# Transposed up and Q/K projections between the down matmuls, and attention run one expert ahead, in a vision tower on 8 cores

## The chip, the cores and the metric

One Trainium2 chip, 8 cores, the same program on each; every core takes 2 of the 16 images (72 tokens). The metric is device microseconds of the slowest core. TensorE is PE here, VectorE DVE, ScalarE ACT, GpSimd POOL, and SP is the engine whose queue issues most DMAs.

## The reference

A small vision tower in fp32 on 36 tokens of width 256 per image: patch embedding; layer 0 with linear attention, an FFN and a mixture of 18 small experts; layer 1 with softmax attention (the reference lays it out so that the image axis is attended over) and, last, four whole encoder layers as experts, all of which are computed. The change is in that last part:

```python
def _encoder_layer(x, iw, ib, ow, ob, l1w, l1b, l2w, l2b, n1w, n1b, n2w, n2b):
    qkv = x @ iw.T + ib
    q, k, v = jnp.split(qkv, 3, axis=-1)              # 16 heads of 16
    ...
    attn = jax.nn.softmax(scores, axis=-1)
    o = jnp.einsum('bhqk,bhkd->bhqd', attn, v).transpose(0, 2, 1, 3).reshape(b, s, d)
    o = o @ ow.T + ob
    x = _layernorm(x + o, n1w, n1b)
    ff = jax.nn.relu(x @ l1w.T + l1b) @ l2w.T + l2b   # 256 -> 1024 -> 256
    return _layernorm(x + ff, n2w, n2b)
gate_logits = x.mean(axis=1) @ gate_w.T + gate_b
_, top_idx = jax.lax.top_k(gate_logits, K)            # K = 2 of 4
...
return jnp.einsum('be,ebsd->bsd', gate_weights * mask, expert_outs)
```

## The kernel before

The program is written per engine, with semaphores by hand: each engine works through its own list in order, and a wait on one instruction holds back all that is behind it on that engine. Weights come from HBM in one sequence of large DMAs on SP, and stay in SBUF. The 72 tokens of a core are one tile; activations stand either as tokens x features (72 partitions) or transposed, features x tokens (128 partitions x 72, in blocks of 128 features).

The order of PE's work in the last part is written out. For each expert e:

- `project_qk`: tokens stationary (72 columns), 512 columns of weights moving, into one PSUM bank; ACT copies the bank to SBUF (`copy_qk`, L1156), PE transposes Q and K in four steps (`transpose_qk`, L539). DVE spreads the transposed K over the heads (`keys`, L1450), ACT adds the bias to Q (`queries`, L1123).
- `project_v` (L532): 256 columns, for experts 1 to 3. ACT copies the tile to SBUF (`copy_v`, L1163), SP issues six DMAs that write three copies of it for each image (L453), and DVE masks the copies by head (`values`, L1441). Expert 0's values are made directly, by two projections of stacked tokens (L821).
- `scores` (L852), DVE's `shift_scores`, ACT's `exponentials`, six transposes (`transpose_probs`, L862), ACT's copies (`probs_t`, L1132 and L1136), and `probs_values` (L877), which needs the masked values. DVE divides by the sums (`normalise_out`, L1471), PE transposes the output (L884), and `project_out` (L896) follows.
- the first norm: DVE's statistics, POOL's root (L465), z; PE transposes z (`transpose_z1`, L539) and ACT makes x1 (`affine1`, L1149).
- `up` (L912): x1 stationary, 512 columns of weights moving, two banks; ACT copies both (`up_copy`, L1167), PE transposes eight blocks (`transpose_up`), and DVE (L1478) and ACT (L1173) take four relus each. `down` (L929): eight matmuls with the hidden block stationary and 256 columns of weights moving.
- the second norm and `accumulate` (L1519), where the gated experts are summed.

In the loop over the experts PE does for expert e: up, then `transpose_probs` and `probs_values` of expert e+1, then the downs of e, among which stand `transpose_out`, `project_qk` of e+2, `project_out` and `project_v` of e+2 (`finish_attention`). Q and K of the next experts share three PSUM banks in turn, so each expert's are projected in its own round. The MoE of layer 0 (L684 and L702) has another pattern: there a 128x128 block of up weights is stationary, 72 token columns move, the result is transposed already, and one down matmul stands behind every up.

Of the kernel before, what the change touches and what calls it, by code (L numbers as in the profile page):

```python
# [168 lines left out]
def build_tower(nc, patches, weights, biases, rows, residuals, router, gate, be2, constants, out):  # L169
# [4 lines left out]
    with ExitStack() as ctx:  # L174
# [35 lines left out]
        ut = sb("ut", [T, FF])  # L210
# [49 lines left out]
        kx = part(P, C, HB, T)  # L260
# [22 lines left out]
        def late_part(*shape, partitions=T):  # L283
# [10 lines left out]
        x1_b = late_part(D)  # L294
# [8 lines left out]
        qt = sb("qt", [P, C, PADDED])  # L303
        mx = sb("mx", [PADDED, HEADS])
        on = sb("on", [PADDED, D])
# [47 lines left out]
        first_k_full, first_k_copied = sem("first_k_full"), sem("first_k_copied")  # L353
        eqk_full, eqk_copied, ev_full, ev_ready = (sem(n) for n in ("eqk_full", "eqk_copied", "ev_full", "ev_ready"))
        ev_copied, ev_dma = sem("ev_copied"), sem("ev_dma")
        eqk_t_full, q_ready, k_ready = sem("eqk_t_full"), sem("q_ready"), sem("k_ready")
# [5 lines left out]
        eup_full, eup_copied, eup_t_full, relu_act, relu_dve = (  # L362
            sem(n) for n in ("eup_full", "eup_copied", "eup_t_full", "relu_act", "relu_dve"))
# [17 lines left out]
        def qk_banks(e):  # L381

            return (f_bank[1], f_bank[0], f_bank[2]) if e == 1 else (a_bank[0], a_bank[1], a_bank[3])

        def up_banks(e):

            if e + 1 < EXPERTS:
                return f_bank[0:2], (f_bank[2], f_bank[0])
            return (a_bank[0], a_bank[2]), (f_bank[2], a_bank[1])
# [31 lines left out]
        rstd_of_norm = [1, 3, 4, 5, 6]  # L421

# [36 lines left out]
        def _(pool):  # L459
# [45 lines left out]
            root()  # L505
            for e in range(EXPERTS):


                pool.wait_ge(z1_ready, e + 1)
                nc.gpsimd.tensor_tensor(x1_b, z[:], gain1[:, e], ALU.mult).then_inc(x1_gained, 1)  # L510
                pool.wait_ge(x1_gained, e + 1)
                pool.wait_ge(bias1_ready, 1)
                nc.gpsimd.tensor_tensor(x1_b, x1_b, bias1[:, e], ALU.add).then_inc(x1_b_ready, 1)
# [4 lines left out]
                if e + 1 < EXPERTS:  # L518
                    root()
                root(1)  # L520

        @block.tensor
        def _(pe):
# [304 lines left out]
            def project_v(e):  # L828

                project(a_bank[2][0:T, 0:D], xt, f"e{e}_qkv", 3 * D, slice(2 * D, 3 * D)).then_inc(ev_full, 1)  # L830

            def transpose_qk(e):
                pe.wait_ge(eqk_copied, e + 1)
                _, q_t, k_t = qk_banks(e)
                transpose_tokens(k_t, qk[:, D:]).then_inc(eqk_t_full, 1)
                transpose_tokens(q_t, qk).then_inc(eqk_t_full, 1)

            def scores(e):
# [3 lines left out]
                else:  # L842

                    pe.wait_ge(attn_taken, e)

                pe.wait_ge(k_ready, C * (e + 1))
                for c in range(C):
                    pe.wait_ge(q_ready, C * e + c + 1)
                    for i in range(IMG):
                        for b in range(2):  # L850
                            r = slice(P // 2 * b, P // 2 * (b + 1))
                            last = nc.tensor.matmul(s_bank[ROW * i:ROW * (i + 1), b, HB * TOK * c:HB * TOK * (c + 1)],  # L852
                                                    qt[r, c, TOK * i:TOK * i + ROW], kx[r, c, :, toks_of[i]],
# [4 lines left out]
            def transpose_probs(e):  # L858
                pe.wait_ge(exp_ready, e + 1)
                for g, n in enumerate(STACKS):  # L860
# [6 lines left out]
            def probs_values(e):  # L867
                pe.wait_ge(ev_ready, e + 1)
                if e == 1:
# [11 lines left out]
            def transpose_out(e):  # L881
                pe.wait_ge(o_ready, IMG * (e + 1))
                for c in range(C):
                    last = nc.tensor.transpose(a_bank[3][:, PADDED * c:PADDED * (c + 1)], on[:, P * c:P * (c + 1)],  # L884
# [3 lines left out]
            def project_out(e):  # L888
                wait_weight(f"e{e}_out")
                o, last = a_bank[4][0:T, 0:D], e == EXPERTS - 1  # L890
                if last:

                    nc.tensor.matmul(o, ident(tokens, T), x_ob[:, e], start=True, stop=False)
# [733 lines left out]
```

## Time and profile before

| | |
|---|---|
| median of 3 runs | 145.26 us (144.93 to 148.56) |
| profiled execution, time | 145.12 us |
| its span, slowest core (core 6) | 142.8 us (the cores: 141.3 to 142.8) |
| PE busy | 131.4 us, 92% |
| PE weight loads (PEld) | 93.4 us, 65% |
| DVE / ACT / POOL busy | 75.1 / 44.8 / 29.3 us |
| read from HBM | 24.79 MB, nearly all by 86 us |

The span lies inside the profiled time; what the time has more (2.3 us) is ahead of the first and behind the last instruction. Busy time of PE takes in the drain of each matmul, and matmuls overlap, so a full PE says little; the timeline, in which each row has its start, tells how far apart groups of matmuls are. An fp32 matmul stands as two records in it, a transpose as one.

### The profile page before, as it was taken

What the parts mean: (1) busy time and instruction counts of PE and PEld (TensorE: products, weight loads), DVE (VectorE), ACT (ScalarE), POOL (GpSimd) and SP (SyncE); (2) the same over time, 40 slices, a digit from 0 to 9 for tenths busy, and PEclk for the clock granted to TensorE, in tenths of its full rate; (3) what the DMA queues carried; (4) which work ended last, traced back from release to release, by engine and by line L of the source; (5) the groups of instructions that cost most, each with busy time, mean ns of one, the idle gap of its engine ahead of it and who ended that gap; (6) DMA issues with size and microseconds to landing.
All of it is one profiled execution on the core that took longest, in us unless ns stands there. A gap on an engine that the chain in (4) does not pass through costs nothing.

```text
span 142.8 us, 2661 instructions; the slowest of 8 cores (141.3 to 142.8 us)
## 1 busy us (share of the span) xinstructions
PE 131.4 (92%) x1025; PEld 93.4 (65%) x1025; DVE 75.1 (53%) x210; ACT 44.8 (31%) x119; POOL 29.3 (21%) x47
## 2 busy tenths in 40 slices
PE   7999788999999998899998988899999999999980
PEld 7886467888898866698896744328564764653440
DVE  0003463402554667395927579754279759935513
ACT  3001720645441140211001254346154532812320
POOL 8101200100100001138208100510018015201701
PEclk9999999999999999999999999999999999999999
DMA  3999999999999999999999960100011001000000
GB/s 84 214 283 312 333 294 328 313 340 314 314 329 330 289 207 164 206 385 366 281 338 308 345 264 39 45 17 0 0 33 36 0 21 41 0 5 0 0 0 21
DMA packets 7245, 25.69 MB, mean 180 GB/s; under 512 B 1317, under 2 KB 2553, under 8 KB 5881
## 3 DMA queue, kind: packets, MB, share of 16 engines
q1 hardware_dynamic: 6944, 25.25, 58.1%
q10 hardware_dynamic: 290, 0.28, 0.6%
q8 instruction: 8, 0.13, 0.4%
q14 instruction: 3, 0.02, 0.1%
HBM read 24.79 MB, written 0.07 MB: 174 GB/s over the span
## 4 chain that ended last, share of the span: by engine, by line
PE 63%; DVE 16%; issue 9%; DMA 5%; POOL 4%; ACT 1%; POOLq 0%; SPq 0%; DVEq 0%; ACTq 0%
PE a_bank L532 5%; PE f_bank L684 5%; PE f_bank L532 5%; DMA w<-in_weights 5%; PE f_bank L912 5%; PE f_bank L545 5%; PE f_bank L929 4%; DVE h L1341 3%; POOL rstd L465 2%; PE a_bank L702 2%; PE a_bank L651 2%; PE s_bank L896 2%; PE a_bank L877 2%; DVE stats L1232 2%; PE f_bank L644 2%
## 5 line engine op out<-in xcount | busy, mean ns | idle before, releaser
L465 POOL TENSOR_TENSOR rstd<-var_eps,minus_half 72x1 f32<-72x1 f32 x14 | 8.2, 588 | 102.0 <-DVE var_eps L1234 92.3
L545 PE MATMUL f_bank<-zeros 128*128 128x128 f32 x118 | 17.8, 306 | 1.3 <-DVE zeros L1269 1.1
L545 PEld LDWEIGHTS f_bank<-zeros 128*128 128x128 f32 x118 | 16.5, 217 | 2.5 <-DVE zeros L1269 1.1
L929 PE MATMUL f_bank<-w,hid 128*72 128x256 f32 x64 | 15.5, 382 | 0.0
L532 PE MATMUL a_bank<-w,xt 128*72 128x256 f32 (+1 forms) x36 | 11.0, 428 | 0.5 <-ACT xt L1077 0.5
L912 PE MATMUL f_bank<-w,x 128*72 128x512 f32 x24 | 11.0, 597 | 0.2 <-ACT x L1149 0.2
L929 PEld LDWEIGHTS f_bank<-w,hid 128*72 128x72 f32 x64 | 8.6, 143 | 3.8
L684 PEld LDWEIGHTS f_bank<-xt,w 128*128 128x128 f32 x72 | 9.8, 191 | 1.1
L684 PE MATMUL f_bank<-xt,w 128*128 128x72 f32 x72 | 9.5, 268 | 0.0
L1232 DVE BATCH_NORM_STATS2 stats<-a_bank 72x6 f32<-72x256 f32 x3 | 1.3, 428 | 12.5 <-PE a_bank L651 7.6
L532 PEld LDWEIGHTS a_bank<-w,xt 128*72 128x72 f32 x36 | 4.8, 143 | 3.5 <-issue 1.8
L912 PEld LDWEIGHTS f_bank<-w,x 128*72 128x72 f32 x24 | 3.1, 142 | 5.9 <-issue 5.0
L1044 ACT ACTIVATE z<-centred,rstd 72x128 f32<-72x128 f32 x5 | 2.0, 401 | 14.8 <-POOL rstd L465 14.8
L1272 DVE BATCH_NORM_STATS2 stats<-a_bank 72x6 f32<-72x256 f32 x1 | 0.4, 428 | 11.7 <-PE a_bank L585 11.7
L1149 ACT ACTIVATE x<-f_bank,bias 128x72 f32<-128x72 f32 x8 | 2.9, 407 | 10.4 <-PE f_bank L539 10.4
L702 PE MATMUL a_bank<-w,scratch 128*72 128x256 f32 x20 | 5.8, 380 | 0.0
L532 PE MATMUL f_bank<-w,xt 128*72 128x256 f32 (+1 forms) x16 | 4.9, 438 | 0.9 <-DVE xt L1251 0.6
L1341 DVE SCALAR_TENSOR_TENSOR h<-a_bank,gates,h 72x256 f32<-72x256 f32 x8 | 3.8, 480 | 3.0 <-PE a_bank L702 2.5
L1091 ACT ACTIVATE scratch<-f_bank 128x144 f32<-128x144 f32 x9 | 2.5, 290 | 8.3 <-PE f_bank L684 8.3
L1128 ACT ACTIVATE scratch<-scratch 100x576 f32<-100x576 f32 x4 | 2.7, 680 | 7.0 <-DVE scratch L1459 7.0
L1478 DVE TENSOR_SCALAR hid<-f_bank,bias 128x72 f32<-128x72 f32 x16 | 3.6, 285 | 2.3 <-PE f_bank L539 2.3
L1488 DVE TENSOR_TENSOR w<-s_bank,w 72x256 f32<-72x256 f32 x3 | 1.3, 420 | 5.8 <-PE s_bank L896 5.8
(249 smaller groups left out, 257.2 us busy)
## 6 DMA issues: line engine op xcount, KB each, us to landing
w<-in_weights SPq DMA_DIRECT2D x10, 1024.0 KB, 26.4
w<-in_weights SPq DMA_DIRECT2D x6, 768.0 KB, 24.7
w<-in_weights SPq DMA_DIRECT2D x8, 512.0 KB, 18.4
w<-in_weights SPq DMA_DIRECT2D x12, 256.0 KB, 18.0
w<-in_residuals SPq DMA_DIRECT2D x1, 1440.0 KB
w<-w SPq DMA_DIRECT2D x18, 36.0 KB
scratch<-in_patches ACTq DMA_DIRECT2D x1, 216.0 KB, 5.4
kc<-in_constants SPq DMA_DIRECT2D x1, 211.0 KB, 9.9
```

Source lines behind the costliest of these rows:

```text
L465: nc.gpsimd.tensor_tensor(rstd[:, n:n + 1], var_eps[:, n:n + 1], minus_half[:], ALU.pow).then_inc(rstd_ready, 1)
L532: last = nc.tensor.matmul(o, lhs[:, k], weight(name, k, n, cols), start=start and k == 0, stop=stop and k == kn - 1)
L545: nc.tensor.matmul(o[:, 0:P], zeros[:], zeros[:], start=True, stop=True)
L644: last = nc.tensor.matmul(ffn_bank[j % len(ffn_bank)][:, 0:T], weight("l0_up", k, FF, slice(P * j, P * (j + 1))), xt[:, k], start=k == 0, ...
L684: last = nc.tensor.matmul(f_bank[e // 2 % 3][:, T * (e % 2):T * (e % 2 + 1)], weight(f"moe_up{g}", k, n * P, slice(P * j, P * (j + 1))), x ...
L702: product = nc.tensor.matmul(total if r < 0 else routed_place(r), act_t[:, e], weight(f"moe_down{g}", j, D, slice(0, D)), start=r >= 0, st ...
L912: product = nc.tensor.matmul(up_banks(e)[0][b][0:T, :], x1[:, k], weight(f"e{e}_up", k, FF, slice(BANK * b, BANK * (b + 1))), start=k == 0 ...
L929: product = nc.tensor.matmul(o, hid[:, k], weight(f"e{e}_down", k, D, slice(0, D)), start=k == 0 and not last, stop=k == FB - 1)
L1149: a.activation(x1[:, c], features(f_bank[2], c), ACT.Identity, scale=bc(f"e{e}_g1", c), bias=bc(f"e{e}_be1", c)).then_inc(x1_ready, 1)
L1232: step(v.bn_stats(stats[:], src))
L1341: v.scalar_tensor_tensor(h[:], routed_place(r), gates[:, r:r + 1], h[:], ALU.mult, ALU.add).then_inc(residual_ready if r == ROUTED - 1 els ...
L1478: v.tensor_scalar(hid[:, j], up_banks(e)[1][0][:, T * j:T * (j + 1)], bc(f"e{e}_b1", j), 0.0, ALU.add, ALU.max).then_inc(relu_dve, 1)
```

## The change

Up, Q and K are projected the other way round: a 128x128 block of the weights is stationary, the 72 tokens move, and the result is transposed as it comes; the copies and the transposes by PE go. `up(e, j)` makes one block of 128 hidden features in one of two PSUM banks, ACT makes all eight relus of an expert, and `down(e, j)` follows two blocks behind, across the round's end. Q and K of experts 1 to 3 are projected around expert 0's attention, ACT copies K with its bias to SBUF, and POOL spreads it over the heads (`keys` on POOL); DVE does so for expert 0 alone. Each round now begins with `probs_values` of the next expert, and its scores run a further expert ahead. The bias product of the gate moves into round 0, and `h` and `x_ob` are added by DVE and not by PE. The three copies of the values for each image, their six DMAs and SP's list are as before.

```diff
@@ POOL
+            def keys(e):
+                pool.wait_ge(k_copied, e)
+                for c in range(C):
+                    nc.gpsimd.tensor_tensor(kx[e][:, c], kt[:, e, c].unsqueeze(1).to_broadcast([P, HB, T]),
+                                            kc[:, K_HALF:K_STACK].unsqueeze(2).to_broadcast([P, HB, T]), ALU.mult
+                                            ).then_inc(k_ready, 1)
...
+            keys(1)
+            root()
+            keys(2)
+            residual1(0)
+            keys(3)
+            gain2_gate(0)
+            root()
+            residual1(1)
+            gain2_gate(1)
...
@@ PE
-            def project_qk(e):
+            def project_qk(e, first=0, stop=2 * C):
                 wait_weight(f"e{e}_qkv")
-                project(qk_banks(e)[0][0:T, :], xt, f"e{e}_qkv", 3 * D, slice(0, 2 * D)).then_inc(eqk_full, 1)
+                for j in range(first, stop):
+                    is_q, c = divmod(j, C)
+                    o = [k_place, q_place][is_q](e)[:, T * c:T * (c + 1)]
+                    f = D * (1 - is_q) + P * c
+                    for k in range(C):
+                        last = nc.tensor.matmul(o, weight(f"e{e}_qkv", k, 3 * D, slice(f, f + P)), xt[:, k],
+                                                start=k == 0, stop=k == C - 1)
+                    if c == C - 1:
+                        last.then_inc([ek_full, eq_full][is_q], 1)
...
             def scores(e):
...
-                    pe.wait_ge(attn_taken, e)
+                    pe.wait_ge(scores_in, e)
+                if e == 2:
+                    pe.wait_ge(k_copied, 3)
+                    pe.wait_ge(q_ready, C * EXPERTS)
...
+            def up(e, j):
                 wait_weight(f"e{e}_up")
+                if FB * e + j >= 2:
+                    pe.wait_ge(relu_ready, FB * e + j - 1)
...
+                for k in range(C):
+                    pe.wait_ge(x1_ready, C * e + k + 1)
+                    product = nc.tensor.matmul(up_place(j), weight(f"e{e}_up", k, FF, slice(P * j, P * (j + 1))), x1[:, k],
+                                               start=k == 0, stop=k == C - 1)
+                product.then_inc(eup_full, 1)
+            def down(e, j):
...
+                pe.wait_ge(relu_ready, FB * e + j + 1)
+                product = nc.tensor.matmul(o, hid[:, j], weight(f"e{e}_down", j, D, slice(0, D)),
+                                           start=j == 0 and not last, stop=j == FB - 1)
...
+            project_qk(0)
+            project_first_v(0)
...
             scores(0)
+            project_qk(1)
             project_first_v(1)
             transpose_probs(0)
+            project_qk(2, 0, 1)
             probs_values(0)
+            scores(1)
+            project_qk(2, 1, 2)
             transpose_out(0)
             project_v(1)
             project_out(0)
+            project_qk(2, 2, 4)
+            pe.wait_ge(scores_in, 2)
+            project_qk(3, 0, 1)
+            transpose_probs(1)
+            project_qk(3, 1, 3)
             transpose_z1(0)
+            project_qk(3, 3, 4)
             for e in range(EXPERTS):
                 n = e + 1
+                if n < EXPERTS:
+                    probs_values(n)
                 up(e, 0)
+                if e:
+                    down(e - 1, FB - 2)
+                up(e, 1)
+                if e:
+                    down(e - 1, FB - 1)
+                if n + 1 < EXPERTS:
+                    scores(n + 1)
+                up(e, 2)
+                if n < EXPERTS:
+                    transpose_out(n)
+                down(e, 0)
+                up(e, 3)
+                down(e, 1)
+                if n + 1 < EXPERTS:
+                    project_v(n + 1)
+                if n < EXPERTS:
+                    project_out(n)
+                up(e, 4)
+                down(e, 2)
                 if e == 0:
+                    gates_transposed()
+                up(e, 5)
+                down(e, 3)
+                if e == 0:
+                    gated_bias()
+                up(e, 6)
+                down(e, 4)
+                if n + 1 < EXPERTS:
+                    transpose_probs(n + 1)
+                up(e, 7)
+                down(e, 5)
                 if n < EXPERTS:
+                    transpose_z1(n)
+            for j in range(FB - 2, FB):
+                down(EXPERTS - 1, j)
@@ ACT, from the loop on
             for e in range(EXPERTS):
                 n = e + 1
+                relu(e, 0)
+                if e == 0:
+                    keys(3)
+                relu(e, 1)
+                if e == 0:
+                    queries(3)
+                relu(e, 2)
                 if n < EXPERTS:
+                    outputs_t(n)
+                relu(e, 3)
+                if n + 1 < EXPERTS:
+                    exponentials(n + 1)
+                    copy_v(n + 1)
+                relu(e, 4)
...
+                relu(e, 5)
+                relu(e, 6)
+                if n + 1 < EXPERTS:
+                    probs_t(n + 1)
+                relu(e, 7)
                 if n < EXPERTS:
+                    affine1(n)
@@ DVE, the loop
             for e in range(EXPERTS):
                 n = e + 1
                 if n < EXPERTS:
                     normalise_out(n)
+                if e:
+                    ffn_norm(e - 1)
+                else:
+                    keep = select(...)
...
                 if n + 1 < EXPERTS:
                     shift_scores(n + 1)
+                if e:
+                    accumulate(e - 1)
+                if n < EXPERTS:
+                    attn_norm(n)
+                    attn_normalised(n)
+                if e == 0:
+                    dve.wait_ge(base_full, 1)
+                    v.tensor_tensor(acc[:], a_bank[2][0:T, 0:D], h[:], ALU.add).then_inc(base_ready, 1)
+                if n + 1 < EXPERTS:
+                    values(n + 1)
+                    sums(n + 1)
+            ffn_norm(EXPERTS - 1)
+            accumulate(EXPERTS - 1)
```

## Rows read from the trace of the kernel before

**Rows 1.** The page, 40 slices: granted TensorE clock in tenths.

```profile
PEclk9999999999999999999999999999999999999999
```

**Rows 2.** Busy time by windows: us, engines, PEclk, DMA share, GB/s.

```profile
76.62:138.67 62.05, 59.79 (x415) 33.52 (x415) 39.25 (x107) 24.03 (x70) 15.19 (x23) 1.00 0.17 58
138.67:142.80 4.13, 0.00 (x0) 0.00 (x0) 1.63 (x5) 0.00 (x0) 0.55 (x1) 0.93 0.06 18
```

**Rows 3.** PE timeline in the MoE: start us, us, engine, line, operands.

```profile
37.66 3.33 PE L684 MATMUL f_bank<-xt,w 128*128 128x72 f32 x28
40.82 0.60 PE L702 MATMUL a_bank<-w,scratch 128*72 128x256 f32 x2
41.25 0.56 PE L684 MATMUL f_bank<-xt,w 128*128 128x72 f32 x4
41.65 0.60 PE L702 MATMUL a_bank<-w,scratch 128*72 128x256 f32 x2
42.09 0.56 PE L684 MATMUL f_bank<-xt,w 128*128 128x72 f32 x4
```

**Rows 4.** Timeline of PE, the round of expert 1.

```profile
106.59 3.64 PE L912 MATMUL f_bank<-w,x 128*72 128x512 f32 x8
110.07 0.68 PE L862 MATMUL a_bank<-kc,scratch 100*108 100x100 f32 x6
110.59 0.80 PE L539 MATMUL f_bank<-kc,ut 72*128 72x72 f32 x8
111.60 0.67 PE L877 MATMUL a_bank<-scratch 108*36 108x48 f32 x24 [0.22 <-DVE scratch L1441]
112.21 1.51 PE L929 MATMUL f_bank<-w,hid 128*72 128x256 f32 x6
113.56 0.34 PE L884 MATMUL s_bank<-kc,on 100*128 100x100 f32 x2
113.73 1.03 PE L532 MATMUL a_bank<-w,xt 128*72 128x256 f32 x4
114.60 1.03 PE L896 MATMUL s_bank<-w,ot 128*72 128x256 f32 x4
...
118.44 0.72 PE L852 MATMUL s_bank<-scratch,qt 64*64 64x144 f32 x16
119.11 3.64 PE L912 MATMUL f_bank<-w,x 128*72 128x512 f32 x8
```

**Rows 5.** Timeline of SP, expert 3's value copies; waits of SP's queue.

```profile
115.20 4.51 SPq L453 DMA_DIRECT2D w<-w  x6
...
SPq L174 <- DMA out<-acc: 1.3, 1, 1.3
```

**Rows 6.** Timeline of DVE (output 0, mask 3) and ACT (value copy 3).

```profile
85.56 0.88 DVE L1471 TENSOR_TENSOR on<-a_bank,mx 36x256 f32<-36x256 f32 x2 [0.86 <-PE a_bank L877]
...
123.03 0.69 DVE L1441 TENSOR_TENSOR scratch<-w,kc 108x512 f32<-108x512 f32 x1
...
114.80 0.38 ACT L1163 ACTIVATE w<-a_bank 72x256 f32<-72x256 f32 x1 [0.33 <-PE a_bank L532]
```

**Rows 7.** ACT groups by line: count | busy us, mean ns | idle.

```profile
L1173 ACT ACTIVATE hid<-f_bank,bias 128x72 f32<-128x72 f32 x12 | 2.9, 323 | 0.0
```

**Rows 8.** POOL groups by line and form.

```profile
L513 POOL TENSOR_TENSOR w<-w 72x256 f32<-72x256 f32 x4 | 3.0, 740 | 0.3
...
L490 POOL TENSOR_TENSOR scratch<-scratch,w 128x768 f32<-128x768 f32 x1 | 1.8, 1807 | 3.4 <-DVE scratch L1371 3.4
```

**Rows 9.** Timeline of DVE: two accumulations.

```profile
108.95 0.81 DVE L1519 SCALAR_TENSOR_TENSOR acc<-xe,rstd,acc 72x256 f32<-72x256 f32 x1
...
140.19 0.48 DVE L1519 SCALAR_TENSOR_TENSOR acc<-xe,rstd,acc 72x256 f32<-72x256 f32 x1 [0.26 <-POOL rstd L465]
```

**Rows 10.** Timeline of PE: matmuls on zeros, at the start and later.

```profile
1.06 4.92 PE L545 MATMUL f_bank<-zeros 128*128 128x128 f32 x22 [1.06 <-DVE zeros L1269]
...
24.24 2.17 PE L545 MATMUL f_bank<-zeros 128*128 128x128 f32 x18
```

More of the change, by code:

```diff
@@ L259, in build_tower @@
         xt3 = part(P, C * IMG, STACK, TOK)
-        kx = part(P, C, HB, T)
+        kx = [part(P, C, HB, T) for _ in range(EXPERTS - 1)]
         v_stack = part(STACK * TOK, IMG, D)
@@ L293, in build_tower @@
         x_ob = early_part(EXPERTS, D)
-        x1_b = late_part(D)
+        x1_b = [late_part(D) for _ in range(2)]
+        kx.append(late_part(C, HB, T, partitions=P))
+        kt = late_part(EXPERTS, C, T, partitions=P)
         attn_sum = late_part(D)
@@ L889, in project_out @@
                 wait_weight(f"e{e}_out")
-                o, last = a_bank[4][0:T, 0:D], e == EXPERTS - 1
-                if last:
-                    nc.tensor.matmul(o, ident(tokens, T), x_ob[:, e], start=True, stop=False)
+                o = a_bank[0][0:T, 0:D]
                 for k in range(C):
@@ L896, in project_out @@
                     product = nc.tensor.matmul(o, ot[:, k], weight(f"e{e}_out", k, D, slice(0, D)),
[L897 removed]
+                                               start=k == 0, stop=k == C - 1)
                 product.then_inc(attn_full, 1)
             def transpose_z1(e):
+                if e + 1 < EXPERTS:
+                    pe.wait_ge(p_t_ready, 2 * (e + 1) + 1)
                 pe.wait_ge(z1_ready, e + 1)
[L902 removed]
@@ L904, in up @@
-            def up(e, b, first=0, stop=C):
+                transpose_tokens(a_bank[0], z).then_inc(z1_t_full, 1)
+            def up(e, j):
                 wait_weight(f"e{e}_up")
-                if b and 0 < e < EXPERTS - 1:
-                    pe.wait_ge(ffn_taken, e)
-                for k in range(first, stop):
-                    pe.wait_ge(x1_ready, C * e + k + 1)
-                    product = nc.tensor.matmul(up_banks(e)[0][b][0:T, :], x1[:, k],
-                                               weight(f"e{e}_up", k, FF, slice(BANK * b, BANK * (b + 1))),
-                                               start=k == 0, stop=k == C - 1)
-                if stop == C:
-                    product.then_inc(eup_full, 1)
@@ L918, in transpose_up @@
-            def transpose_up(e, b):
-                pe.wait_ge(eup_copied, 2 * e + b + 1)
-                transpose_tokens(up_banks(e)[1][b], ut[:, BANK * b:], FB // 2).then_inc(eup_t_full, 1)
-            def down(e, first, stop):
-                wait_weight(f"e{e}_down")
-                o, last = f_bank[1][0:T, 0:D], e == EXPERTS - 1
-                for k in range(first, stop):
-                    pe.wait_ge([relu_dve, relu_act][k // (FB // 2)], FB // 2 * e + k % (FB // 2) + 1)
-                    product = nc.tensor.matmul(o, hid[:, k], weight(f"e{e}_down", k, D, slice(0, D)),
-                                               start=k == 0 and not last, stop=k == FB - 1)
-                if stop == FB:
-                    product.then_inc(ffn_full, 1)
@@ new lines, in gates_transposed, with gated_bias @@
+            def gates_transposed():
+                pe.wait_ge(ev_copied, 2)
+                pe.wait_ge(gate_ready, 1)
+                nc.tensor.transpose(a_bank[2][0:EXPERTS, 0:T], gw[:], ident(tokens, T)).then_inc(gate_t_full, 1)
+            def gated_bias():
+                pe.wait_ge(gates_dma, 16 * 3)
+                pe.wait_ge(gate_t_ready, 1)
+                nc.tensor.matmul(a_bank[2][0:T, 0:D], gw_t[:], be2_rows[:], start=True, stop=True).then_inc(base_full, 1)
+            project_qk(0)
@@ L1122, in queries, with keys @@
                 for c in range(C):
-                    a.activation(qt[:, c, 0:T], features(qk_banks(e)[1], c), ACT.Identity, bias=bc(f"e{e}_bq", c)
+                    a.activation(qt[:, e, c, 0:T], features(q_place(e), c), ACT.Identity, bias=bc(f"e{e}_bq", c)
                                  ).then_inc(q_ready, 1)
+            def keys(e):
+                act_e.wait_ge(eq_full, e + 1)
+                for c in range(C):
+                    k = a.activation(kt[:, e, c], features(k_place(e), c), ACT.Identity, bias=bc(f"e{e}_bk", c))
+                k.then_inc(k_copied, 1)
             def exponentials(e):
```

288 lines of the change are left out of this document (101 added, 187 removed).

## The prediction, made before the changed kernel had run

> **What bounds the kernel now.** I read the page first, for the slices: the TensorE clock is granted in full in each [rows 1], so durations of one stretch can be used in another. Then the windows: the stretch that the change touches, from expert 0's first matmul to the last down matmul, is 62.05 us, with PE busy 59.8 of it, and 4.13 us without PE follow (the last norm and the output DMA) [rows 2]. Last the timeline of PE, for the pace: busy time takes in the drain of each matmul, so I take the distance from one row's start to the next. Expert 1's round lasts from 106.59 to 119.11, 12.5 us, nearly all of it PE work in order [rows 4]. So PE's queue sets the end, and two things can move it: less work on PE, or less standing of PE for another engine.
>
> **Work on PE.** Every fp32 matmul is two records. The old up of one expert is 8 records in 3.48 us (106.59 to 110.07), its eight transposes some 0.55 (110.59 to 111.60 less a wait), and eight down matmuls 0.43 each [rows 4]. The new up is 16 matmuls with a 128x128 block of weights stationary and 72 columns moving, laid between the downs. The MoE stage already runs this very pattern: four such records take 0.40 us (41.25 to 41.65) and the down after them 0.44 (41.65 to 42.09), 0.83 a pair; alone, 28 of them take 3.16 us, 0.113 each [rows 3]. So up and down cost 8 x 0.83 = 6.6 us an expert in place of 7.5. Q and K: four records of 512 columns, 1.74 us at the old up's pace, and four transposes, 0.3, become 16 records of 0.113, 1.81. Two residual matmuls on the identity (0.43 each) go. In all 4 x 0.9 + 4 x 0.23 + 0.86 = 5.4 us less, if each saving is full; I use 4.9, with 0.45 for each pair of ups that follow one another without a down. That would be the gain if nothing new made PE wait.
>
> **What waits.** Each value tile of experts 1 to 3 goes a long way: `project_v`, ScalarE's copy (L1163), six DMAs on SP (L453), the mask on DVE (L1441), `probs_values`. The rows: expert 3's projection ends where the next matmul starts, 114.60; the copy runs from 114.80 for 0.38; the six issues from 115.20 take 4.51 us, one after the other; a DMA lands about 1.3 us after its issue ended (the output's), so 121.0; the mask takes 0.69 [rows 5, 6]. With 0.1 of handing over that is 7.2 us from the projection's end to `probs_values`. I use 7.3. Before, more PE work than that lay between: the mask began at 123.03, 8.4 us after the projection, and DVE's own order set that [rows 6]. The change leaves copy, DMAs and mask as they are, and shortens what lies between. `project_v(n+1)` now stands behind the second down of a round, and `probs_values(n+1)` is the first step of the next round. Between them PE has `project_out` 0.87, three pairs 2.5, six transposes 0.52, a pair 0.83 and z's transposes 0.13: 4.85 us [rows 3, 4]; in round 0 the gate's transpose and bias make it 5.35. So PE stands 2.45 and 1.95 us, with all its queue behind it.
>
> **The sum, as a walk along PE.** Ahead of value projection 1, DVE normalised output 0 from 85.56 for 0.88 us, having stood 0.86 for PE [rows 6]; two transposes (0.17) and the projection (0.87) followed, to 87.6. In the new order the second value tile of expert 0 comes 1.0 us later, since expert 1's Q and K go ahead of it on PE; DVE's stand covers 0.86 of that, so the end is between 87.6 and 87.8, and I take 87.6.
> - `probs_values(1)`: 87.6 + 7.3 = 94.9. Ahead of it PE has 4.2 us (0.87, twelve Q/K matmuls of 0.226, 0.52, 0.13), so it stands 3.1.
> - To the end of projection 2: `probs_values` 0.61 to 0.66; then a new wait, since `scores(2)` writes over expert 3's Q and K, which ScalarE empties between the first two relus: 0.45 + 0.2 + 1.7 (relu, two keys, relu, two queries: six ScalarE instructions of this size, which take 0.24 back to back and 0.32 alone [rows 7], 1.45 to 1.94) + 0.1 = 2.45, of which PE stands 1.55; scores 0.66 (118.44 to 119.11), up 0.45, transposes 0.17, down 0.43, pair 0.83, projection 0.87: 6.5 us, at 101.4.
> - `probs_values(2)` at 101.4 + 7.3 = 108.7; projection 3 ends 0.66 + 1.66 + 0.66 + 0.57 + 1.26 + 0.87 = 5.7 later, 114.4; `probs_values(3)` at 121.7.
> - From there 0.66, the rest of round 2 7.8 (eight ups of 0.40, eight downs of 0.43, `project_out` 0.87, transposes 0.17 and 0.13), 0.8 for x1 (z transposed, a ScalarE step, and no other work to cover it), and the last round's 8 ups and 10 downs with the 0.43 bias, 8.0: 17.3, at 139.0.
> - The tail's 4.13 stays [rows 2]: 143.1, against a span of 142.8.
>
> That is 0.3 us longer: the 4.9 saved, and the old stands (about 4.7, what is left of 62.05), come back as stands of 3.1, 1.55, 1.95, 2.45 and 0.8, 9.9 us. The profiled execution took 145.12 and the median of the runs is 145.26: **145.5 us**.
>
> **Costs put at nothing.** ScalarE gives up eight copies of 512 columns and takes 16 more relus (0.32 each [rows 7]): even, and a relu has 1.26 us until up j+2 wants its bank. DVE loses its relus and three experts' keys. POOL gains six key products of 128x288, which no row shows: between 0.74 (72x256) and 1.81 us (128x768) [rows 8]; I take 0.8, nearest in columns. At that `scores(1)` waits no longer for them than for ScalarE's queries; at 1.8 projection 1 comes some 1.5 us later. SP issues the same 18 copies. Extra waits on PE's up steps are met long before they are read. Below nothing: hand-overs may be 0.1 shorter at ten places, 1 us.
>
> Keys on POOL run beside DVE. An accumulation took 0.81 us while POOL worked and 0.48 without [rows 9], so 0.33 for each meeting; in round 0 these hide in the 0.5 us that the copy of projection 2 leaves. The Trainium skill (SBUF — State Buffer, Who interferes with whom) calls it an exclusive lock between a two-input DVE instruction and a GpSimd instruction that reads SBUF; by that rule a meeting costs up to the other's whole length, and the result would be up to 1 us later. The trace agrees in sign.
>
> **Rivals.**
> *The copies do not bind* (faster). For it: PE's stream has no other large stand; if `probs_values` found its values ready, the three stands of 7.5 us go, and 145.5 - 7.5 = 138.0. Against it: six issues in 4.51 us are in the trace, on the same queue with the same instructions. It decides at a way of 4.85 us instead of 7.3. Each 1 us off it would bring 3.
> *The clock falls in a stand* (slower). The place is the 3.1 us ahead of `probs_values(1)`, again ahead of `probs_values(3)`; the old stage never stood over 0.6. What a fall costs: the first 22 matmuls on zeros took 4.92 us, 0.22 each, where 18 later ones took 2.17, 0.12 each [rows 10]; so some 4.6 us ran at half rate before full speed, 2.3 us lost. One fall gives 147.8, two 150.1. Against it: after the last matmul the mean granted clock of 4.13 us is still 0.93 [rows 2], so with 0.5 as the lower level (1.2 GHz) it was low for 0.14 of them, and fell only 3.5 us after PE had stopped. It decides where a stand reaches that; 3.1 is close, and the slowest of eight cores counts. The Trainium skill (TensorE: Matmul & The Clock Gate, Why this matters for your kernels) warns of idle gaps between bursts of matmuls in this sense; it adds no number to the above.
> *The block loads do not hide*: a pair would cost 4 x 0.113 + 0.43 = 0.88. Some 25 pairs lie on the walk: 1.2 us more, 146.7.
>
> **Chances and range.** The forecast with the hidden loads' rival: 0.65; its own range is 144.0 (hand-overs, an earlier projection 1) to 148.0 (loads, POOL at its upper price). Copies that do not bind, in part or whole: 0.17, of which most lies below 142.4. A clock that falls: 0.18, two thirds of it above 148.2. About 2% (142.4 to 148.2) is what can be told from no change here. Reaching to one fall and to copies somewhat shorter, the range is 143.0 to 149.2, and leaves out 0.2. Faster by over 2%: 0.16; within: 0.64; slower: 0.20.
>
> **What would show it.** In the changed profile: PE idle ahead of `probs_values`, two to three us, three times, released by DVE's mask; that mask released by the copies' DMAs, its start some 6 us after ScalarE's copy; one more stand of 1.5 us ahead of `scores(2)`, released by ScalarE; an up and down pair at 0.83; granted clock 1.0 throughout. I am wrong if PE runs from round to round without standing, or if value copies land sooner than 5.9 us after the copy.

## The result, and the profile after

The changed kernel takes **152.5 us** (median; 151.8 to 153.0) where the kernel before took 145.1 in the same session: ratio **1.052 [1.050, 1.054]**, 7.4 us slower. The forecast was 145.5 in a range of 143.0 to 149.2. In one run further down, of 153.8 us, all four cores of one die had a low clock for much longer than the others (0.88 to 0.91 in the mean); nothing is concluded from it.

The profiled execution took 151.82 us, its slowest core (core 3) 149.8. On the page, two rows against [rows 1]:

```profile
PE   7996979999999988999999992889959985998980
PEclk9999999999999999999999999555999996599998
```

The clock, full in every slice before, is down to about half in three slices and again in two later ones. The timeline of PE on core 3 shows what stands ahead of them (start us, us, engine, line, operands; in brackets the idle time before and who ended it):

```profile
90.98 0.32 PE L569 MATMUL a_bank<-kc,z 72*128 72x72 f32 x2 [0.81 <-DVE z L1516]
...
93.88 1.09 PE L919 MATMUL a_bank<-scratch 108*36 108x48 f32 x24 [2.14 <-DVE scratch L1471]
94.90 1.98 PE L960 MATMUL f_bank<-x,w 128*128 128x72 f32 x8
97.88 1.24 PE L890 MATMUL s_bank<-scratch,qt 64*64 64x144 f32 x16 [0.99 <-ACT qt L1160]
...
111.92 0.67 PE L919 MATMUL a_bank<-scratch 108*36 108x48 f32 x24 [1.69 <-DVE scratch L1471]
...
117.84 1.03 PE L935 MATMUL a_bank<-w,ot 128*72 128x256 f32 x4
...
119.10 0.60 PE L977 MATMUL f_bank<-w,hid 128*72 128x256 f32 x2
119.53 0.56 PE L960 MATMUL f_bank<-x,w 128*128 128x72 f32 x4
119.93 0.60 PE L977 MATMUL f_bank<-w,hid 128*72 128x256 f32 x2
...
125.20 1.10 PE L919 MATMUL a_bank<-scratch 108*36 108x48 f32 x24 [2.34 <-DVE scratch L1471]
...
127.14 1.06 PE L977 MATMUL f_bank<-w,hid 128*72 128x256 f32 x2
...
128.76 1.06 PE L977 MATMUL f_bank<-w,hid 128*72 128x256 f32 x2
...
137.42 0.66 PE L960 MATMUL f_bank<-x,w 128*128 128x72 f32 x4 [0.60 <-ACT x L1193]
```

PE stands (it waits, its next step ready in its list) three times for about two us ahead of `probs_values` (L919), released by DVE's mask, and once ahead of `scores(2)` (L890), released by ScalarE: the stands of the forecast, at its places. Part of the first one, 0.81 us, comes earlier, ahead of z's transposes (L569). The same rows show the clock: `probs_values` takes 0.67 us at 111.92, and 1.09 at 93.88 and 1.10 at 125.20. The windows of core 3 from 76.62 us on, cut near where the granted clock changes (us, busy time of PE, PEld, DVE, ACT, POOL, then PEclk, DMA share, GB/s):

```profile
76.62:93.92 17.30, 14.05 (x152) 12.12 (x153) 11.03 (x23) 6.88 (x22) 5.80 (x9) 1.00 0.53 192
93.92:104.20 10.28, 9.29 (x66) 7.48 (x67) 4.98 (x14) 3.25 (x11) 1.92 (x3) 0.50 0.00 0
104.20:124.60 20.40, 16.98 (x147) 13.11 (x145) 9.64 (x25) 8.63 (x26) 5.67 (x9) 1.00 0.08 24
124.60:131.50 6.90, 6.30 (x44) 5.48 (x45) 3.84 (x10) 1.50 (x5) 0.29 (x1) 0.51 0.00 0
131.50:145.63 14.13, 13.53 (x91) 10.99 (x89) 4.13 (x13) 4.92 (x15) 3.71 (x6) 1.00 0.01 2
```

0.50 is 1.2 GHz. From the first stands on it stays there for 10.2 us and from the last for 6.8; PE is busy for 9.29 + 6.30 = 15.6 us of them, with work that takes about half of that at the full clock (a down and an up take 1.62 us from 127.14 to 128.76, and 0.83 from 119.10 to 119.93). All eight cores fell at the first stands, for 6.8 or 10.2 us, six of them again near 125 us, and one (core 0) also near 111 us, for 3.4. Last, the way of expert 3's values, on ACT, SP and DVE, against [rows 5, 6]:

```profile
118.04 0.38 ACT L1201 ACTIVATE w<-a_bank 72x256 f32<-72x256 f32 x1
...
118.44 4.64 SPq L460 DMA_DIRECT2D w<-w  x6
...
124.45 0.69 DVE L1471 TENSOR_TENSOR scratch<-w,kc 108x512 f32<-108x512 f32 x1 [3.21 <-DMA w<-w]
```

From the projection's end (117.84, where the next row starts) to `probs_values` (125.20) it is 7.36 us; 7.3 was used.

### The profile page after: what moved, and what is told of

Read it like the earlier page. It is cut to its first block, busy times and chain, and to the rows that moved or that the text cites. A ratio compares the mean times of both kernels' runs of the same rounds, so it can differ in the third digit from the quotient of the medians.

```text
span 149.8 us, 2882 instructions; the slowest of 8 cores (146.0 to 149.8 us)
## 1 busy us (share of the span) xinstructions
PE 132.2 (88%) x1113; PEld 109.9 (73%) x1113; DVE 70.5 (47%) x189; ACT 46.0 (31%) x128; POOL 33.2 (22%) x53
## 4 chain that ended last, share of the span: by engine, by line
PE 66%; DVE 11%; SPq 8%; issue 6%; DMA 4%; ACT 2%; POOL 2%; POOLq 0%; DVEq 0%
PE f_bank L575 8%; SPq L460 8%; PE f_bank L960 8%; PE f_bank L977 6%; PE f_bank L714 5%; PE a_bank L562 4%; DMA w<-w 4%; PE f_bank L562 3%; DVE h L1371 3%; PE a_bank L732 2%; PE a_bank L681 2%; PE a_bank L919 2%; DVE scratch L1471 2%; PE a_bank L603 2%; PE f_bank L674 2%
## 5 line engine op out<-in xcount | busy, mean ns | idle before, releaser
L960 PEld LDWEIGHTS f_bank<-x,w 128*128 128x128 f32 x128 | 21.6, 222 | 4.7 <-issue 2.4
L960 PE MATMUL f_bank<-x,w 128*128 128x72 f32 x128 | 21.7, 301 | 0.6 <-ACT x L1193 0.6
L1205 ACT ACTIVATE hid<-f_bank,bias 128x72 f32<-128x72 f32 x32 | 10.3, 322 | 30.8 <-PE f_bank L960 30.7
L919 PE MATMUL a_bank<-scratch 108*36 108x48 f32 (+1 forms) x96 | 3.5, 238 | 6.2 <-DVE scratch L1471 6.2
L919 PEld LDWEIGHTS a_bank<-scratch 108*36 108x36 f32 (+1 forms) x96 | 3.1, 142 | 6.8 <-DVE scratch L1471 6.8
L562 PE MATMUL a_bank<-w,xt 128*72 128x256 f32 x24 | 6.9, 416 | 0.5 <-ACT xt L1114 0.5
L977 PEld LDWEIGHTS f_bank<-w,hid 128*72 128x72 f32 x48 | 5.9, 165 | 0.0
L1471 DVE TENSOR_TENSOR scratch<-w,kc 108x512 f32<-108x512 f32 x3 | 2.1, 692 | 7.6 <-DMA w<-w 7.6
L562 PEld LDWEIGHTS a_bank<-w,xt 128*72 128x72 f32 x24 | 3.6, 159 | 2.5 <-issue 1.4
L1508 DVE TENSOR_TENSOR w<-a_bank,w 72x256 f32<-72x256 f32 x4 | 1.7, 421 | 7.0 <-PE a_bank L935 7.0
```

Of the source, the lines that this page charges most:

```text
L562: last = nc.tensor.matmul(o, lhs[:, k], weight(name, k, n, cols), start=start and k == 0, stop=stop and k == kn - 1)
L919: last = nc.tensor.matmul(a_bank[2][rows_of[i], f], pt[0:n * TOK, g, rows_of[i]], v_stack[0:n * TOK, i, f], start=True, stop=True)
L960: product = nc.tensor.matmul(up_place(j), weight(f"e{e}_up", k, FF, slice(P * j, P * (j + 1))), x1[:, k], start=k == 0, stop=k == C - 1)
L977: product = nc.tensor.matmul(o, hid[:, j], weight(f"e{e}_down", j, D, slice(0, D)), start=j == 0 and not last, stop=j == FB - 1)
L1205: a.activation(hid[:, j], up_place(j), ACT.Relu, bias=bc(f"e{e}_b1", j)).then_inc(relu_ready, 1)
L1471: v.tensor_tensor(v_stack[:], copies, kc[0:m, K_STACK:K_IMAGE].unsqueeze(1).to_broadcast([m, IMG, D]), ALU.mult).then_inc(ev_ready, 1)
```

## The experiments

Theory: the walk of the forecast is right in its work and its stands, and what came on top is the clock, which falls (from 1.0 to 0.5) in those stands or just behind them. Rival: the new stream of narrow matmuls lets the clock fall by itself, stand or none. Each kernel is the changed one with the edit shown, except where the kernel before is named. The kernel before took 144.9 us in each of these sessions.

### Zeros in the stands

```diff
# fill: n matmuls of zeros; the waits for a free bank ahead of each are left out here
+            fill(f_bank[0], 2)
             transpose_z1(0)
...
+                fill(f_bank[0], [8, 7, 9][e])
                 probs_values(n)
...
+                    fill(a_bank[3], 5)
                     scores(2)
```

> The changed kernel, with matmuls of zeros laid into the places where TensorE stands: 2 ahead of z's transposes of output 0, 8 ahead of probs_values(1), 5 ahead of scores(2), 7 and 9 ahead of probs_values(2) and (3). Nothing else changes, and the waits stay. Theory (a stand lets the clock fall, and the half rate behind it is what the change loses beyond the forecast): the granted clock stays at 1.0 from the first matmul of expert 0 to the last down on every core, projection to probs_values still takes about 7 us, and the time is about 145.5 us (144 to 147). Rival (the new stream of narrow matmuls of 72 columns lets the clock fall by itself, stand or none): the clock still falls to 0.5 near 94 us and again later, and the time stays at 151 to 153 us.

Measured: **145.38 us** (145.31 to 145.49), ratio 1.0035 [1.0022, 1.0048]. PE on core 3 around the first stands, and the window of the stage:

```profile
90.71 0.66 PE L984 MATMUL f_bank<-zeros 128*128 128x128 f32 x4
91.68 0.32 PE L569 MATMUL a_bank<-kc,z 72*128 72x72 f32 x2 [0.32 <-DVE z L1531]
...
92.28 2.00 PE L984 MATMUL f_bank<-zeros 128*128 128x128 f32 x16
94.57 0.67 PE L919 MATMUL a_bank<-scratch 108*36 108x48 f32 x24 [0.30 <-DVE scratch L1486]
95.17 1.11 PE L960 MATMUL f_bank<-x,w 128*128 128x72 f32 x8
96.12 1.33 PE L984 MATMUL s_bank<-zeros 128*128 128x128 f32 x10
97.47 0.72 PE L890 MATMUL s_bank<-scratch,qt 64*64 64x144 f32 x16
```

```profile
76.62:139.20 62.58, 60.89 (x564) 51.11 (x562) 34.20 (x86) 24.85 (x79) 18.08 (x28) 1.00 0.14 52
```

The zeros do nothing but keep PE at work while it would stand; the waits and their lengths stay. The clock is 1.00 throughout, on all eight cores, and 7.1 us are gone. The rival is out: the narrow stream is the same in both kernels. What is left is the time that the forecast's sum gave.

### Zeros in some of the stands

```diff
# late: only ahead of probs_values(2), (3)
+                fill(f_bank[0], [0, 7, 9][e])
...
# early: only the 2, 8 and 5 of the first round
```

> The changed kernel with matmuls of zeros only ahead of probs_values(2) and (3); the stands of 0.8, 2.1 and 1.0 us of the first round stay empty. Theory (each fall has its stand, and the price is what the low stretch holds): the clock falls near 94 us on every core, for 6.8 to 10.2 us, and nowhere later before the end; half of 6.8 to 10.2 us of TensorE's work is lost, so 145.4 + 3.4 to 5.1 = 148.8 to 150.5 us. Rival (once it has fallen, the narrow stream lets it fall again without a stand): low again behind 111 us, and 151 us or more.

Measured: **149.4 us** (149.1 to 151.4), ratio 1.030 [1.027, 1.033]. All eight cores fell once, near 95 us, for 6.8 or 10.2 us, and none again before the end. As the theory had it. Core 3, from its fall on:

```profile
95.28:105.52 10.24, 9.25 (x45) 6.88 (x45) 4.76 (x14) 3.61 (x12) 1.90 (x3) 0.50 0.00 0
105.52:143.19 37.67, 36.93 (x309) 30.26 (x307) 17.62 (x46) 14.46 (x45) 9.66 (x15) 1.00 0.04 13
```

> The changed kernel with matmuls of zeros in the stands of the first round alone (2, 8 and 5 of them); the stands of 1.7 and 2.3 us ahead of probs_values(2) and (3) stay empty. Theory (stand by stand): the clock holds until 112 us, then falls on some cores behind the 1.7 us stand and on most behind the 2.3 us one, for 3.4 to 6.8 us each; the slowest core decides, 145.4 + 3.4 = 148.8 us (147.1 to 150.5). Rival (only the stands of the first round, three in a row, bring it down): 145.4 us, clock 1.0.

Measured: **149.96 us** (149.3 to 150.2), ratio 1.034 [1.030, 1.038]. This is in the theory's range. Two cores fell behind the stand of 1.3 to 1.4 us ahead of `probs_values(2)`, all eight in or behind the one of 2.1 to 2.2 ahead of `probs_values(3)`, for 3.4 or 6.8 us. Core 0, timeline of PE and windows:

```profile
118.29 0.29 PE L569 MATMUL a_bank<-kc,z 72*128 72x72 f32 x2
120.69 0.67 PE L919 MATMUL a_bank<-scratch 108*36 108x48 f32 x24 [2.12 <-DVE scratch L1483]
121.30 0.67 PE L960 MATMUL f_bank<-x,w 128*128 128x72 f32 x4
121.80 0.90 PE L977 MATMUL f_bank<-w,hid 128*72 128x256 f32 x2
122.49 0.97 PE L960 MATMUL f_bank<-x,w 128*128 128x72 f32 x4
```

```profile
95.00:121.96 26.96, 23.49 (x225) 18.74 (x225) 16.08 (x42) 11.61 (x37) 7.58 (x12) 1.00 0.06 18
121.96:125.37 3.41, 3.41 (x16) 2.94 (x14) 1.46 (x5) 0.90 (x3) 0.00 (x0) 0.50 0.00 0
```

This is the row to learn from. PE stood from 118.58 to 120.69, took up its work at full speed (0.50 us from one row's start to the next up to 121.80), and the clock fell at 121.96, when it had worked for 1.3 us. The fall came 3.4 us after the stand had begun, though the stand was over after 2.1. That delay is not a fixed one either. On core 1 the clock fell at 121.26, 1.7 us after PE had stopped and still inside the stand, and the first row behind the stand already ran slow:

```profile
121.73 1.10 PE L919 MATMUL a_bank<-scratch 108*36 108x48 f32 x24 [2.20 <-DVE scratch L1483]
```

### A stand in the kernel before

```diff
# kernel before
-        "norm4": 8}
+        "norm4": 0}
```

> The kernel before, without the matmuls of zeros that it runs under norm 4, ahead of the MoE's first matmuls, so that TensorE stands there about 2 to 3 us; nothing else changes. Theory (a stand of about 2 us is enough for a fall, whatever follows): the granted clock falls to 0.5 in or behind that stand, for some 7 us as in the changed kernel, with real matmuls at half rate in it: 2 to 3.5 us longer than before, 147 to 148.6 us. Rival (the old stream after a stand of this length keeps its clock, and the fall needs the new stream): the clock stays at 1.0 there and the time at 145.1 us.

Measured: **146.9 us** (146.4 to 147.6), ratio 1.014 [1.010, 1.018]. On core 0 PE stands 1.93 us, and in the window behind it the clock is at 0.50 on core 0 and at 1.00 on core 3, which stood as long:

```profile
75.59 0.28 PE L560 MATMUL a_bank<-kc,z 72*128 72x72 f32 x1 [1.93 <-DVE z L1245]
```

```profile
76.03:79.44 3.41, 3.14 (x8) 1.83 (x9) 1.75 (x6) 0.11 (x1) 2.66 (x4) 0.50 0.98 326
...
76.03:79.44 3.41, 3.34 (x22) 2.43 (x22) 2.41 (x7) 0.91 (x3) 2.35 (x4) 1.00 0.96 338
```

Three of eight cores fell, for 3.4 or 6.8 us. So the old stream falls too, as the theory had it; that a stand of this length is enough on every core was wrong, and the time lies just below what was expected.

### Values without copies

```diff
-            project_v(1)
...
+            project_stacked_v(1, 0)   # as expert 0's: 108 stacked tokens, two images
+            project_stacked_v(1, 1)
...
-                if n + 1 < EXPERTS:
-                    project_v(n + 1)
...
                     transpose_probs(n + 1)
+                    project_stacked_v(n + 1, 0)
+                    project_stacked_v(n + 1, 1)
# and no copy on ScalarE, no DMAs on SP; DVE's mask reads the bank
```

> The changed kernel, with the values of experts 1 to 3 projected straight from the stacked tokens, as those of expert 0 are, so that ScalarE's copy of the values and the six DMAs of each expert are gone. TensorE does about 1 us more of projection per expert. Theory (the way over the copies makes the stands ahead of probs_values, and they make the clock fall): the three stands of 2.1, 1.7 and 2.3 us shrink to under 0.5, 6 us of stand for 3 us of work; with a clock of 1.0 that gives about 142 us (140.5 to 143.5). One stand of about 1 us ahead of scores(2) is left. First rival (another wait stands right behind the copies, DVE's mask itself or the gates): the stands stay above 1 us, and the time is 144 us or more. Second rival (the narrow stream lets the clock fall): low clock for 7 us or more, 146 to 149 us.

Measured: **144.8 us** in the median, with runs of 143.5, 144.7, 144.9 and 153.8. The stands ahead of `probs_values` are gone; the one ahead of `scores(2)` is left:

```profile
93.61 1.11 PE L957 MATMUL f_bank<-x,w 128*128 128x72 f32 x8
95.92 1.24 PE L887 MATMUL s_bank<-scratch,qt 64*64 64x144 f32 x16 [1.20 <-ACT qt L1158]
```

In the profiled execution the clock fell in that 1.2 us on cores 0 and 5 alone: their spans are 142.6 and 143.0 us, the other six 138.4 to 139.8. Where it held, the theory's 142 us was about right (138.4 to 139.8 with some 2 us around the span). The metric takes the slowest core, and so the time lies above the theory's range. The second rival is not borne out by it: the clock fell in a stand, and the same stream kept it on six cores.

The next kernel takes that stand away too:

```diff
             affine1(0)
+            keys(3)
+            queries(3)
             for e in range(EXPERTS):
                 relu(e, 0)
-                if e == 0:
-                    keys(3)
                 relu(e, 1)
-                if e == 0:
-                    queries(3)
```

> As the kernel with values straight from the stacked tokens, and ScalarE also empties keys(3) and queries(3) ahead of its first two relus in place of among them. Theory (scores(2) waits for these two, as the walk said): its stand of 1 us goes, while the first relu comes about 1 us later, which up has banks to cover; 0.5 to 1 us faster than the kernel without this step, about 141 us. Rival (the stand moves to up j+2 of round 0, which waits for the relu, or the slot was free anyway): the same time as without, within 0.3 us.

Measured: **140.38 us** (140.0 to 141.1), ratio 0.969 [0.966, 0.973]. The clock stays up on all eight cores, and between 87 us and the end of PE (134.2) core 3 stands once for more than 0.3:

```profile
125.98 0.65 PE L957 MATMUL f_bank<-x,w 128*128 128x72 f32 x4 [0.59 <-ACT x L1191]
```

Same work, two ScalarE steps earlier: 4.4 us in the medians, far more than the 1.2 of the stand itself. The 0.5 to 1 us that had been expected counted the stand and left out the clock.

### A shorter way

```diff
-                for i in range(IMG):
-                    for s in range(STACK):
+                for i, s in [(0, 0), (0, 1), (0, 2), (1, 0)]:
                         sp.dma_start(v_copies[...], v_tok[toks_of[i]])
...
                 a.activation(v_tok, a_bank[2][0:T, 0:D], ACT.Copy)
+                for i, s in [(1, 1), (1, 2)]:
+                    act_e.dma_start(v_copies[...], v_tok[toks_of[i]])
```

> The changed kernel, with two of the six copies of each value tile issued by ScalarE behind its own copy, in place of SP; SP issues four. Theory (the way of 7.2 us is set by six issues of 0.75 one after the other): the way is 1.5 us shorter, so the stands ahead of probs_values(1), (2), (3) are 0.65, 0.2 and 0.85 us in place of 2.1, 1.7 and 2.3; 4.4 us of stand go, which at a clock of 1.0 is 145.4 - 4.4 = 141 us; with the clock low for 3.4 or 6.8 us on some core, 142.7 to 144.4. First rival (issue time is not what sets it: two queues at once share what moves the bytes): the stands stay within 0.4 us of the old ones, and the time is above 150. Second rival (ScalarE, 1.5 us later with relu 4 of each round, makes up 6 stand): the stands move there, 1 us in each of two rounds.

Measured: **145.3 us** in the median (143.7 to 148.2, too far apart for a verdict), above the 142.7 to 144.4 that the theory gave it with a low clock. Expert 3's copies on SP and ACT and the mask on DVE, core 3:

```profile
115.15 3.00 SPq L459 DMA_DIRECT2D w<-w  x4
...
115.15 1.51 ACTq L1204 DMA_DIRECT2D w<-w  x2
...
119.51 0.69 DVE L1474 TENSOR_TENSOR scratch<-w,kc 108x512 f32<-108x512 f32 x1 [1.56 <-DMA w<-w]
```

From the first issue to the mask it is 4.36 us where the changed kernel took 6.01 (118.44 to 124.45): 1.65 off, and the two issues that SP gave up are 1.64 (4.64 less 3.00). The Trainium skill (DMA: Bandwidth & Descriptors, Issuing engines are not separate DMA queues) says that starting DMAs on several engines saves only the time it takes to start them, and that this is usually small against the DMA itself; the rows agree with the first, and differ in the second: here it was 4.64 of the 6.01 us.

The issues are not all of the way, though. From expert 3's projection to `probs_values(3)` it is 5.7 us on core 3 and four others, but 6.6 to 7.25 on cores 0, 2 and 6. On core 0 the mask came 2.4 us after the last issue (114.23 to 116.64), where core 3 took 1.4. What holds these landings up is not in the traces. Core 6 had the longest stand from it, 2.02 us, and its clock fell there:

```profile
121.74 1.09 PE L918 MATMUL a_bank<-scratch 108*36 108x48 f32 x24 [2.02 <-DVE scratch L1474]
```

Seven of eight cores fell at the first round's stands (0.7 to 0.8, 0.85 and 1.0 to 1.2 us), cores 2 and 6 a second time at this one (1.4 and 2.0 us), and these two are the slowest (145.4 and 146.4). Core 0, which stood as long in the first round and 1.54 us ahead of `probs_values(3)`, kept its clock; its span is 139.1, the 141 us of the theory. ScalarE's later relus made no stand of PE; that its two issues put off expert 1's exponentials did, 0.70 us ahead of `transpose_probs(1)`, where the changed kernel stood 0.81 for z.

> As the kernel with two copies issued by ScalarE, and two steps moved: each later value projection stands right behind transpose_out, two downs and an up earlier (1.26 us), with ScalarE's copy ahead of relu 3; and keys(3), queries(3) are emptied ahead of the first relus. Theory: ahead of probs_values(2) and (3) nothing is left to wait for (1.5 + 1.26 is more than 2.34), ahead of probs_values(1) 0.65 us, ahead of scores(2) nothing; TensorE does 2.6 us less than with values straight from the stacked tokens (140.4 us), so 138.0 to 138.9 us and a clock of 1.0. Rival (the clock still falls behind the 0.65 and 0.8 us stands of the first round): low for 3.4 us or more on some core, 140 to 142 us.

Its further edits: `project_v(n + 1)` directly behind `transpose_out(n)`, its copy ahead of `relu(e, 3)`, and `keys(3)`, `queries(3)` as above. Measured: **142.3 us** in the median (140.0 to 143.8); the ratio, for the two fastest of four runs, is 0.972 [0.964, 0.981], faster, by 2% or not is open. The theory's 138.0 to 138.9 was missed, and the rival's case came: on cores 2 and 4 the clock fell at the first round's two stands, on the others, with the same stands, it did not. Ahead of `probs_values(3)`, where nothing was to be left, cores 0 and 6 stood 1.2 us, and kept their clock. Core 2, then core 1:

```profile
93.70 1.09 PE L918 MATMUL a_bank<-scratch 108*36 108x48 f32 x24 [0.85 <-DVE scratch L1473]
...
92.98 0.67 PE L918 MATMUL a_bank<-scratch 108*36 108x48 f32 x24 [0.85 <-DVE scratch L1473]
```

The spans are 140.8 and 139.9 with the fall, 136.5 to 138.0 without.

> As the kernel with two copies issued by ScalarE and the steps moved, with matmuls of zeros in the stands that it has left: three ahead of transpose_probs(1) and three ahead of probs_values(1), two ahead of probs_values(3), each about 0.24 us, so that they end inside the stand. Theory (on the cores that lost time there the clock alone was it): no core falls below a clock of 0.99 before the tail, and the slowest core is at the span of the cores without a fall, 136.5 to 138.2 us, so 138.4 to 140.1 us, and the runs scatter by under 1 us in place of 3.8. Rival (the scatter comes from the copies on two queues, which land late on some cores): 140 to 143.8 us, with stands of over 1 us on the slowest core at a clock of 1.0.

Measured: **139.9 us** (139.4 to 141.5), ratio 0.968 [0.964, 0.973], as the theory had it. In the profiled execution no core fell in the attention and FFN rounds. The runs scatter by 2.1 us, where under 1 had been expected, as two of six were above 141: in the profiled one core 6 had a low clock for 3.4 us near 7 us, long before the change; in the other (core 3 at 139.7, mean clock 1.0) the cause is not in a trace, and stays open. A late landing of the copies, the rival, is not ruled out there.

### The fastest

```diff
# as the kernel of 142.3 us (two copies from ScalarE, steps moved; no zeros), and for expert 1:
-            project_v(1)
...
             transpose_probs(1)
+            project_stacked_v(1, 0)
+            project_stacked_v(1, 1)
```

> As the kernel with two copies issued by ScalarE and the steps moved, but expert 1's values projected straight from the stacked tokens, so that the stands ahead of transpose_probs(1) and probs_values(1) lose their cause; no matmuls of zeros. Theory: 1.6 us of stand go for 0.9 us of projection, nothing over 0.7 us is left in the first round and the clock stays at 1.0 on nearly every core: 139.0 to 140.2 us, under the 140.4 us with all values projected so, as TensorE does 1.7 us less and stands 0.9 us ahead of probs_values(2) and (3). Rival (late landings on some cores make the stand ahead of probs_values(3) 1.2 us or more, and a core's clock falls there): 140.5 to 142.5 us.

Measured: **139.11 us** (138.7 to 139.3), ratio **0.960 [0.958, 0.961]**: faster than both kernels. Its largest stands from 86 us on, on its slowest core:

```profile
86.63 1.05 PE L936 MATMUL a_bank<-w,ot 128*72 128x256 f32 x4 [0.50 <-ACT ot L1189]
...
115.57 0.67 PE L920 MATMUL a_bank<-scratch 108*36 108x48 f32 x24 [0.59 <-DVE scratch L1475]
125.03 0.65 PE L961 MATMUL f_bank<-x,w 128*128 128x72 f32 x4 [0.59 <-ACT x L1195]
```

## Why the prediction was wrong, point by point

- **Work on PE**: right. The pair of up and down is 0.83 us (119.10 to 119.93 above). Two side figures do not come out of the rows, and the walk uses neither: 110.59 to 111.60 less a wait of 0.22 is 0.79 us and not 0.55 for eight old transposes, and the old stands of 4.7 us are a remainder, where [rows 2] leave 2.3 us without busy PE.
- **What waits**: right. The way was 7.36 us for 7.3, and it binds: without the copies, or with a way 1.65 us shorter, the stands go or, on most cores, shrink. The rival that the copies do not bind is out.
- **The walk**: right at a clock of 1.0. The stands were 0.81 + 2.14 (forecast 3.1), 0.99 (1.55), 1.69 (1.95), 2.34 (2.45) and 0.60 (0.8). The one ahead of `scores(2)` was over-sized: 1.20 at full clock, in the kernel with values without copies. With zeros in the stands the stage took 63.0 us (76.20 to 139.20) for a forecast of 62.4, and no step of the walk is off by more than 0.4; the slowest core's span was 143.4 (143.1), the time 145.38 (145.5).
- **Costs put at nothing**: nothing in the runs speaks against them. A key product on POOL took 0.66 to 0.69 us (0.8), and a pair of up and down hides its block loads. No run takes the meetings of DVE and POOL by themselves.
- **The step that failed** is the rival's: the clock "fell only 3.5 us after PE had stopped. It decides where a stand reaches that". The mechanism and both places had been named, and were given 0.18 for this reason. What [rows 2] showed was the delay from PE's stop to the fall, in a stretch in which PE never started again. It says nothing of how long PE has to stand for a fall to come: behind 2.12 us it came too, after a delay of 3.4, into work that had begun again. So the forecast's 3.1 us were held to be just too short; they came as 0.8 and 2.1 with matmuls between, and took the clock on all eight cores. Of the signs that the prediction named, "granted clock 1.0 throughout" is the one that failed outright. Nor is the delay one number. [rows 2] are those of core 6, and its 3.6 us were the shortest of the eight cores in that execution, which go up to 5.0 (core 7's row is below). In the kernel with zeros in the first round it was 1.7 to 3.4 us from PE's stop ahead of `probs_values(3)`. Why it differs, and why a stand takes the clock of one core and not of another, no run here settles.
- **The price of a fall** was too low as well: 2.3 us, from a low stretch of 4.6 at the kernel's start [rows 10]. Low stretches lasted up to 10.2 us; with falls only at the first stands the time was 4.0 us above 145.4 (149.4), with falls only later 4.6 (149.96). The two do not add up to the 7.1 of both, but the time goes with how long the slowest core's clock was low: 10.2 us of it with falls only first (core 3), 3.4 + 6.8 = 10.2 with falls only later (core 5, which fell twice there), and 17.1 in the changed kernel (core 3). That is 4.0, 4.6 and 7.1 us of time, 0.39 to 0.45 us for each us of low clock.

Core 7 of the kernel before, for 4.15 us from its last matmul on, still at the full clock:

```profile
138.05:142.20 4.15, 0.00 (x0) 0.00 (x0) 1.63 (x5) 0.00 (x0) 0.55 (x1) 1.00 0.06 18
```

The loss against the kernel before, 7.4 us, is then 0.5 for the balance of work against stands (the ratio with zeros in the stands) and 7.1 for the clock (152.5 less 145.4, medians of two sessions, whence the sum of 7.6).

## What to carry to other kernels

Price a stand of TensorE twice: its length, and the half rate that may follow it; a change that trades work for stands of the same sum loses the second. A delay measured at the end of a kernel is no threshold: ask what stand would be needed, not how long the fall took. Where a stand can't be taken away, matmuls on zeros in it held the clock and cost next to nothing (at one place, ahead of `probs_values(2)`, they ran 0.1 us past the wait), but the better way is to take away its cause (here 140.4 and 139.1 us against 145.4 with zeros).

## What had not been expected of the hardware

No length of stand parts the falls from the rest. In the profiled executions, stands and the cores whose clock fell in them or just behind:

| Where | Stands, us | Cores that fell |
|---|---|---|
| values without copies, keys(3) and queries(3) early | 0.5 and 0.6, far apart | 0 of 8 |
| two copies from ScalarE, steps moved: first round | 0.7 to 0.8, then 0.85 | 2 of 8 |
| the same, ahead of probs_values(3) | 1.2 on two cores | 0 of 2 |
| two copies from ScalarE: first round | 0.7 to 0.8, 0.85, 1.0 to 1.2 | 7 of 8 |
| values without copies, ahead of scores(2) | 1.2 | 2 of 8 |
| two copies from ScalarE, ahead of probs_values(3) | 1.4, 1.5 and 2.0 on three cores | 2 of 3 (not at 1.5) |
| zeros in the first round, ahead of probs_values(2) | 1.3 to 1.4 | 2 of 8 |
| changed kernel, ahead of probs_values(2) | 0.9 to 1.9 | 1 of 8 |
| kernel before, a stand made | 1.93 | 3 of 8 |
| changed kernel, ahead of probs_values(3) | 2.1 to 3.1 | 6 of 8 |
| zeros in the first round, ahead of probs_values(3) | 2.1 to 2.2 | 8 of 8 |
| changed kernel, and the one with zeros only later: first round | 0.8, then 2.1 | 8 of 8 each |

Two cores of the changed kernel, which had stood 2.1 and 2.7 us ahead of probs_values(3), kept their clock, while two cores with 1.2 us lost it elsewhere. With eight cores and the slowest counting, a stand that takes the clock on one core in four can already set the time: 144.8 us against 140.4 without that stand of 1.2. Once low, the clock stayed so for 3.4, 6.8 or 10.2 us in these stages.
